# Reordering VectorE's operations, the identity matmuls and the return of PSUM banks in a fused attention and FFN kernel

## The diff under test

Four functions of VectorE are split: `fuse_math` into `fuse_gate` and `fuse_up`, `scores` into `scores` and `subtract`, `tree` into `halve1`, `halve2` and `halve3`, `weigh` into `weight` and `weigh`, each with the operations and waits it had. The loop over groups then issues them in another order, in which other operations stand between most of them and their producers. On TensorE a unit waits for the fourth of ScalarE's six operations on the unit two before, where it waited for all six. The identity matmuls of `sums` move from the head of the slot to its middle, behind the projection.

```diff
 def vector_engine(e): ...
             for t in range(NG + 3):
                 if t % 8 == 0 and t < NG:
                     maxima(t // 8)
+                fused = []
+                while n_fuse < NU and n_fuse <= slot_of(t) - 1:
+                    fused.append(n_fuse)
+                    n_fuse += 1
                 if t < NG:
-                    scores(t)
+                    scores(t)              # multiplies only
+                if 0 <= t - 1 < NG:
+                    halve1(t - 1)          # waits for a_exp of t - 1
+                if t < NG:
+                    subtract(t)
+                if 0 <= t - 1 < NG:
+                    halve2(t - 1)
+                for u in fused[:1]:
+                    fuse_gate(u)
+                if 0 <= t - 1 < NG:
+                    halve3(t - 1)
+                for u in fused[:1]:
+                    fuse_up(u)
                 for u in range(slot_of(t - 1) + 1 if t else U0, slot_of(t) + 1):
                     for ti in range(4, 16):
                         if ln_slot(ti) == u:
                             stats(ti)
-                while n_fuse < NU and n_fuse <= slot_of(t) - 1:
-                    fuse_math(n_fuse)
-                    n_fuse += 1
                 while n_fa < 60 and NU + (n_fa // 4 * 16 + 12 + n_fa % 4) // 2 + 1 <= slot_of(t):
...
-                if 0 <= t - 1 < NG:
-                    tree(t - 1)
+                for u in fused[1:]:
+                    fuse_gate(u)
+                if t >= 3:
+                    weight(t - 3)
+                for u in fused[1:]:
+                    fuse_up(u)
                 if t >= 3:
                     weigh(t - 3)

 def unit_start(u):                         # TensorE
...
                 if u >= 2:
-                    e.wait_ge(a_ffn, 6 * (u - 1))
+                    e.wait_ge(a_ffn, 6 * (u - 2) + 4)

             for u in range(NSLOT):
-                for t in GROUPS_AT[u]:
-                    if 0 <= t - 2 < NG:
-                        sums(t - 2)
                 if u < NU:
...
                         if c == 7:
                             for t in GROUPS_AT[u]:
                                 if 0 <= t - 5 < NG:
                                     project(t - 5)
+                                if 0 <= t - 2 < NG:
+                                    sums(t - 2)
...
                     down_block(2 * (u - NU))
                     for t in GROUPS_AT[u]:
                         if 0 <= t - 5 < NG:
                             project(t - 5)
+                        if 0 <= t - 2 < NG:
+                            sums(t - 2)
                     down_block(2 * (u - NU) + 1)
```

More of the change, by code:

```diff
@@ L583, in evict_q, with fuse_gate @@
                 o._wait_ge(p_q, x + 1).then_inc(v_q, 1)
-            def fuse_math(u):
+            def fuse_gate(u):
                 b, g = u % 2, u % 3
@@ L589, in fuse_math, with fuse_up @@
                                 ALU.mult)._wait_ge(a_ffn, 6 * (u + 1)).then_inc(v_fuse, 1)
+            def fuse_up(u):
+                b, g = u % 2, u % 3
+                g_v = gs[:, g * TT:(g + 1) * TT]
                 e.tensor_tensor(g_v, g_v, us[:, b * TT:(b + 1) * TT],
@@ L642, in scores @@
                     [128, 2, NE, 64])
-                m4 = smax[:, i * 128:(i + 1) * 128].rearrange(
-                    "p (i n) -> p i n", i=2).unsqueeze(2).broadcast_to([128, 2, NE, 64])
                 if t >= 6:
@@ L647, in scores, with subtract @@
                 e.tensor_tensor(ev, q4, k4, ALU.mult).then_inc(v_S, 1)
+            def subtract(t):
+                s, i = t // 8, t % 8
+                ev = E_b[:, (t % 6) * 4096:(t % 6 + 1) * 4096].rearrange("p (i e n) -> p i e n", i=2, e=NE)
+                m4 = smax[:, i * 128:(i + 1) * 128].rearrange(
+                    "p (i n) -> p i n", i=2).unsqueeze(2).broadcast_to([128, 2, NE, 64])
                 if i == 0:
@@ L650, in scores, with halve1 @@
                 e.tensor_tensor(ev, ev, m4, ALU.subtract)._wait_ge(v_S, t + 1).then_inc(v_msub, 1)
-            def tree(t):
+            def halve1(t):
                 ev = E_b[:, (t % 6) * 4096:(t % 6 + 1) * 4096].rearrange("p (i f) -> p i f", i=2)
                 l1 = zl1[:, :].rearrange("p (i f) -> p i f", i=2)
-                l2 = zl2[:, :].rearrange("p (i f) -> p i f", i=2)
-                l3 = zl3[:, (t % 2) * 512:(t % 2 + 1) * 512].rearrange("p (i f) -> p i f", i=2)
                 if t:
@@ L662, in tree, with halve2 @@
                                 ALU.add)._wait_ge(a_exp, t + 1).then_inc(v_l1, 1)
+            def halve2(t):
+                l1 = zl1[:, :].rearrange("p (i f) -> p i f", i=2)
+                l2 = zl2[:, :].rearrange("p (i f) -> p i f", i=2)
                 if t:
@@ L666, in tree, with halve3 @@
                                 ALU.add)._wait_ge(v_l1, t + 1).then_inc(v_l2, 1)
+            def halve3(t):
+                l2 = zl2[:, :].rearrange("p (i f) -> p i f", i=2)
+                l3 = zl3[:, (t % 2) * 512:(t % 2 + 1) * 512].rearrange("p (i f) -> p i f", i=2)
                 if t >= 2:
@@ L670, in tree, with weight @@
                                 ALU.add)._wait_ge(v_l2, t + 1).then_inc(v_l3, 1)
-            def weigh(t):
+            def weight(t):
                 s, i = t // 8, t % 8
                 o = (s % 2) * 4096 + 3072 + i * 128
-                ev = E_b[:, (t % 6) * 4096:(t % 6 + 1) * 4096].rearrange("p (i e n) -> p i e n", i=2, e=NE)
                 if t:
@@ L679, in weigh @@
                                 ALU.mult)._wait_ge(a_rz, 2 * (t + 1)).then_inc(v_u, 1)
+            def weigh(t):
+                ev = E_b[:, (t % 6) * 4096:(t % 6 + 1) * 4096].rearrange("p (i e n) -> p i e n", i=2, e=NE)
                 u4 = u_b[:, :].rearrange("p (i n) -> p i n", i=2).unsqueeze(2).broadcast_to([128, 2, NE, 64])
@@ L694, in vector_engine @@
                 if u >= 2:
-                    fuse_math(u - 2)
+                    fuse_gate(u - 2)
+                    fuse_up(u - 2)
                 if u < 4:
```

## The program it belongs to

```python
def _L0_attn_ref(x, Wqkv, bqkv, Wout, bout):        # x as (N, L, 32, 64)
    qkv = jnp.einsum('nlck,cki->nlci', xc, Wqkv) + bqkv
    q, k, v = jnp.split(qkv, 3, axis=-1)
    scores = jnp.einsum('nlcd,nled->nldce', q, k) / Kk ** 0.5
    attn = jax.nn.softmax(scores, axis=-1)
    ctx = jnp.einsum('nldcm,nlcd->nldm', attn, v).transpose(0, 1, 3, 2)
    out = jnp.einsum('nlck,ko->nlco', ctx, Wout) + bout

def _L0_ffn_ref(x, w_gate, w_up, w_down, s_gate, s_up, s_down):
    gate = jax.nn.silu(_qmatmul(x, w_gate, s_gate))
    up = _qmatmul(x, w_up, s_up)
    return _qmatmul(gate * up, w_down, s_down)

xn = _layernorm(x)
return x + _L0_attn_ref(xn, ...) * _silu(_L0_ffn_ref(xn, ...))
```

## Where the time went without the edit

| what | us |
| --- | --- |
| median of 3 runs | 3411.16 |
| lowest, highest | 3404.51, 3564.57 |
| profiled execution's own time | 3434.38 |
| its span, slowest core | 3432.8 |
| TensorE matmuls busy | 3167.0 (92%) |
| VectorE busy | 2875.1 (84%) |
| ScalarE busy | 2440.4 (71%) |

### Profiler output for the unedited kernel

One profiled execution on the slowest core, in us unless ns is written; L12 is line 12 of the kernel. 1 busy time (PEld: TensorE's weight loads), 2 busy tenths in 40 slices (PEclk: granted clock), 3 DMA queues, 4 the chain that ended last, 5 costly groups with the idle time before them and its releaser, 6 DMA issues.

```text
span 3432.8 us, 43107 instructions; the slowest of 8 cores (3383.1 to 3432.8 us)
## 1 busy us (share of the span) xinstructions
PE 3167.0 (92%) x14848; PEld 1339.3 (39%) x14848; DVE 2875.1 (84%) x3060; ACT 2440.4 (71%) x3025; POOL 428.9 (12%) x638
## 2 busy tenths in 40 slices
PE   7788999999899999999998999999998998999997
PEld 1333333344334334333343443434443443344443
DVE  4667778899899899898999789999986997999952
ACT  3677777888888888888888777875644564556542
POOL 0011111000000000000000000001211221121220
PEclk9989988999999999999999889999988999999999
DMA  6655665454544454444454443458869888879866
GB/s 193 218 174 180 186 189 152 105 130 101 129 111 129 111 132 114 129 108 117 111 135 112 123 109 99 113 134 253 234 186 285 235 238 281 239 225 279 241 199 212
DMA packets 241956, 579.15 MB, mean 169 GB/s; under 512 B 19664, under 2 KB 134352, under 8 KB 220752
## 3 DMA queue, kind: packets, MB, share of 16 engines
q0 software_dynamic: 91008, 391.70, 42.6%
q1 hardware_dynamic: 150736, 184.69, 17.1%
HBM read 231.88 MB, written 92.27 MB: 94 GB/s over the span
## 4 chain that ended last, share of the span: by engine, by line
PE 48%; DVE 23%; issue 13%; ACT 9%; DMA 7%; SPq 0%; DVEq 0%; POOL 0%; ACTq 0%; POOLq 0%
PE pb L779 16%; PE pb L781 15%; PE pb L807 11%; DVE E_b L647 6%; DVE zl L661 4%; DVE E_b L650 4%; DVE zl L665 2%; DMA y_fm<-fin 2%; PE pb L830 2%; DMA fin<-s_d 2%; DMA wring<-wd_pk 1%; ACT E_b L497 1%; PE pb L764 1%; ACT e L442 1%; PE pb L818 1%
## 5 line engine op out<-in xcount | busy, mean ns | idle before, releaser
L779 PE MATMUL pb<-xn,wring 128*128 128x512 bf16 x4096 | 1621.9, 396 | 32.0 <-ACT sig L457 20.8
L781 PE MATMUL pb<-xn,wring 128*128 128x512 bf16 x4096 | 1618.9, 395 | 0.0
L497 ACT ACTIVATE E_b<-E_b 128x4096 bf16<-128x4096 bf16 x256 | 924.3, 3610 | 397.2 <-DVE E_b L650 396.7
L807 PE MATMUL pb<-xn,wring 128*128 128x512 bf16 x4096 | 955.7, 392 | 20.1 <-DMA wring<-wd_pk 14.1
L779 PEld LDWEIGHTS pb<-xn,wring 128*128 128x128 bf16 x4096 | 412.1, 101 | 593.7 <-issue 234.8
L647 DVE TENSOR_TENSOR E_b<-qkv 128x4096 bf16<-128x4096 bf16 x256 | 584.9, 2285 | 31.6 <-PE pb L830 31.6
L807 PEld LDWEIGHTS pb<-xn,wring 128*128 128x128 bf16 x4096 | 399.9, 100 | 532.4 <-issue 154.1
L650 DVE TENSOR_TENSOR E_b<-E_b,smax 128x4096 bf16<-128x4096 bf16 x256 | 586.7, 2292 | 8.9
L681 DVE TENSOR_TENSOR E_b<-E_b,u_b 128x4096 bf16<-128x4096 bf16 x256 | 586.7, 2292 | 8.7
L781 PEld LDWEIGHTS pb<-xn,wring 128*128 128x128 bf16 x4096 | 412.9, 101 | 464.3 <-issue 105.2
L908 POOL DMA_DIRECT2D E_b<-E_b x256 | 225.6, 881 | 1511.6 <-DVE E_b L681 1393.0
(11 more groups left out here) (68 smaller groups left out, 1928.4 us busy)
## 6 DMA issues: line engine op xcount, KB each, us to landing
E_b<-E_b POOLq DMA_DIRECT2D x256, 512.0 KB, 5.2
wring<-wd_pk POOLq DMA_DIRECT2D x256, 512.0 KB, 5.4
wring<-wgu_pk POOLq DMA_DIRECT2D x100, 1024.0 KB, 6.0
fuse_d<-gs SPq DMA_DIRECT2D x256, 128.0 KB, 1.7
qkv<-qkv_d SPq DMA_DIRECT2D x32, 1024.0 KB, 6.8
xn<-fuse_d SPq DMA_DIRECT2D x16, 2048.0 KB, 10.7
qkv_d<-fin SPq DMA_DIRECT2D x48, 512.0 KB, 6.9
fin<-x_fm SPq DMA_DIRECT2D x64, 256.0 KB, 4.5
```

The costliest lines, as they stand in the source:

```text
L497: e.activation(ev, ev, AF.Exp)._wait_ge(v_msub, t + 1).then_inc(a_exp, 1)
L779: e.matmul(pb[2 * (u % 2)][:, 0:TT], wring[:, w + c * 128:w + (c + 1) * 128], rv, start=(c == 0), stop=(c == CH - 1))
L781: o = e.matmul(pb[2 * (u % 2) + 1][:, 0:TT], wring[:, w + (CH + c) * 128:w + (CH + c + 1) * 128], rv, start=(c == 0), stop=(c == CH - 1))
L807: o = e.matmul(pb[jj][:, 0:TT], wring[:, (b % 4) * 2048 + mi * 128:(b % 4) * 2048 + (mi + 1) * 128], xn[:, q * 8192 + mi * TT:q * 8192 + ( ...
```

## A guess before measuring

TensorE was taken to bound the kernel, with VectorE close behind. About two thirds of TensorE's 141 us of waits, 95 us, were to return: 3411 - 95 = 3316, given as 3320 us, range 3240 to 3410.

## Measured

Change in run time: -4.4%.

The changed kernel is faster: the ratio of its times to those of the kernel before is 0.9561, with a 95% interval of 0.9509 to 0.9614. Its executions took 3254.29, 3254.57, 3266.34, 3346.79 and 3614.61 us (the median that the metric takes is of the last four, 3306.57).

What follows compares the result with a forecast made beforehand.

Steps and rivals of the forecast that it cites:

- the two waits that made up the sum: TensorE's waits at the identity matmuls for the third halving, 120.2 us, and for PSUM banks, 20.8 us.
- TensorE bounds the kernel, with VectorE close behind: At 1000 us TensorE is busy 560 of 600 us, VectorE 544; late in the down projection 465 and 456 of 500.
- The identity matmuls' later place covers their stall, 120 of the 141 us that the sum was made of: TensorE's identity matmuls, some 4 us later, cover the mean 2.3 us wait for the third halving and most long ones.
- The banks' wait should nearly go: TensorE's 20.8 us wait for PSUM banks nearly goes, as ScalarE's fourth operation gives them back instead of the sixth.
- The distance from the producers saves about 0.10 us each, room for TensorE: On VectorE, some 5.4 pairs in each of 256 groups save 139 us, not itself on TensorE's path.
- Two halvings ahead of the gate hide part of the sigmoid's wait: VectorE stood 264.7 us for the sigmoid; two halvings now ahead of the gate hide part, with no size given.
- Two thirds of 141 us, and nothing for the clock: Of TensorE's 141 us of waits 95 us return, since some come back elsewhere; a higher granted clock is counted as nothing.
- The term of the clock: Fewer stalls may raise TensorE's granted clock, 0.98 and 0.97 in the stretches read; nothing was counted for it.
- The way to the slower side: the first halving ahead of the subtraction waits for the exponential: Subtraction and ScalarE's next exponential come 1.2 us later per group; if a quarter lands on the path, about 3490 us.

## Afterwards

### Why the direction held and the sum did not

**The main cause.** Most of the gain came because VectorE's halvings no longer stand behind its wait for ScalarE's sigmoid. With that one step alone, the halvings put ahead of the FFN multiplications and nothing else changed, the kernel took 3271.74 and 3273.88 us where it took 3399.72 and 3401.81 us (0.962; the whole change has 0.9561). The stage of the FFN units 29 to 256 on core 6 took 1943.3 us before, 1847.7 with that step and 1812.8 with the whole change, so the step has 95.6 of 130.5 us. In the whole change two halvings stand ahead of the first FFN multiplication of a turn and the third just behind it; all three stand ahead of the second, where 107 of the 116 us of that wait fall. No run takes the halvings' place back and leaves the rest of the change.

One turn of VectorE in the kernel before, core 6, shows it (start, duration, engine, line; L588 is the multiplication with the sigmoid, L661 to L669 are the halvings, L497 is ScalarE's exponential, L818 the identity matmuls):

```profile
1231.03 3.62 ACT L497 ACTIVATE E_b<-E_b 128x4096 bf16<-128x4096 bf16 x1 [1.47 <-DVE E_b L650]
...
1241.47 0.42 DVE L590 TENSOR_TENSOR gs<-gs,us 128x512 bf16<-128x512 bf16 x1
1243.73 0.63 ACT L457 ACTIVATE sig<-e 128x512 bf16<-128x512 f32 x1
1244.39 0.42 DVE L588 TENSOR_TENSOR gs<-gs,sig 128x512 bf16<-128x512 bf16 x1 [2.50 <-ACT sig L457]
...
1245.19 1.22 DVE L661 TENSOR_TENSOR zl<-E_b 128x2048 bf16<-128x2048 bf16 x1
...
1254.62 3.62 ACT L497 ACTIVATE E_b<-E_b 128x4096 bf16<-128x4096 bf16 x1 [1.46 <-DVE E_b L650]
...
1257.28 0.42 DVE L669 TENSOR_TENSOR zl<-zl 128x512 bf16<-128x512 bf16 x1
...
1257.96 0.38 PE L818 MATMUL pb<-zl,ident 128*128 128x128 bf16 x4 [1.79 <-DVE zl L669]
```

The exponential that the halving at 1245.19 reads had ended at 1231.03 + 3.62 = 1234.65. VectorE did nothing for 2.50 us, because the instruction in front wanted a sigmoid, and then ran the halvings. The bill comes one turn later: from the sigmoid at 1244.39 to the end of the next third halving at 1257.70 VectorE works without a gap for 13.3 us, two sets of halvings among it, and TensorE stands 1.79 us; on the way the next exponential, at 1254.62, has stood 1.46 us for its subtraction. With the halvings ahead, one set (1.22 + 0.69 + 0.42 us, about 2.4 with the gaps) falls into the time of the wait and drops out of this way, and equally out of the way from the sigmoid to the next subtraction, exponential and bank. This is read from one turn; that it is the halvings, and not just any work put ahead of the wait, is what a run with the weighing there in their stead shows: as much work (2.5 us), and 0.996 of the time. The same timeline shows that VectorE takes nothing out of turn: the ready halving stays behind the waiting multiplication. The Trainium skill says this on its page "TensorE: Matmul & The Clock Gate" (Step-by-step: what each phase is for): TensorE alone reorders among the engines. The trace agrees for VectorE, with these 2.50 us.

The forecast was 3320 us, from 3240 to 3410; 0.9561 of 3411 us is 3261 us. Direction and range held, the range with some luck: the two waits that made up the sum are not what carried the gain, and the step that carried it had no price. Point by point:

- *TensorE bounds the kernel, with VectorE close behind.* This held: TensorE is now busy for 1782.77 of 1813 us in the FFN units.
- *The identity matmuls' later place covers their stall, 120 of the 141 us that the sum was made of.* This step failed as the carrier of the sum. The stall does go (in the FFN units from 88 us to 11 with that part alone), but the kernel gains only 0.7% by it (0.9933), since the wait for PSUM banks rises from 27 to 86 us. The stall was read as a cost of its own, and it was the first of two ends of one lateness. In the down projection the later place seems even to cost: with VectorE's new order alone this stage takes 1008.7 us on core 0 and 1009 to 1026 on all cores, in the whole change 1031.5 on core 0 and 1018 to 1034 on the four undisturbed ones. The rows of the changed kernel on core 0 show what took the place of a stall at the identity matmuls of 40.9 us before:

```profile
ACT lnz L489 <- PE pb L853: 304.9, 63, 13.7
PE pb L842 <- DMA wring<-wd_pk: 41.4, 12, 7.9
```

  ScalarE waits longer for the sums (195.3 us before), and TensorE for the weights of the down projection. Why the weights come late was not tried; they are issued on GpSimd's queue behind DMAs that wait for the weighing.
- *The banks' wait should nearly go.* With the banks given back earlier alone it fell from 27.4 to 14.6 us, and the stage by 14.6 us on core 6, by the clock and not by idle time; in the whole change the wait is still 22.9 us. The fourth operation ends only some 1.3 us before the sixth (the fifth and sixth take 0.73 and 0.63).
- *The distance from the producers saves about 0.10 us each, room for TensorE.* The size of one was right (0.60 us from start to start where it was 0.72), the number of pairs too high: VectorE's busy time fell by 87 us over the kernel, where the forecast had 139, since 5.4 pairs were counted for each of the 256 groups. In the down projection there are no FFN multiplications to set between, and beside the FFN units the weight and the weighing are parted only in turns with two units. The worth was smaller still: with every producer adjacent again and the rest of the change in place the kernel still takes 0.9634 (0.9575 to 0.9693), an interval that overlaps that of the whole change. On the FFN stage it is 13.6 us.
- *Two halvings ahead of the gate hide part of the sigmoid's wait.* This is where the cause lay, in a half sentence and with no price. It was booked as VectorE's idle time. In the FFN stage that fell from 148 to 57 us with the halvings ahead alone, and to 116 us in the whole change, where VectorE is busy for 70 us less. So the length of the wait doesn't tell the worth; what counted was what stood behind it.
- *Two thirds of 141 us, and nothing for the clock.* This term was too small, and it stood on the wrong step: 95 us were forecast and the measured gain is about 150 us (4.39% of 3411), while the two parts that the 95 us were to come from, the identity matmuls' place and the banks, add only 21 to 22 us to the FFN stage once the halvings stand ahead. Of the 130 us of the FFN stage some 93 are waits of TensorE and some 38 its clock, which went from 0.98 to 1.00. The term of the clock should have been taken from the trace of before: after a stall of 2.89 us the matmuls of core 2 took 0.63 us where they take 0.38, for nearly 3 us.

```profile
1505.19 0.58 PE L779 MATMUL pb<-xn,wring 128*128 128x512 bf16 x1 [2.89 <-ACT sig L457]
...
1505.99 0.63 PE L779 MATMUL pb<-xn,wring 128*128 128x512 bf16 x1
...
1508.24 0.38 PE L779 MATMUL pb<-xn,wring 128*128 128x512 bf16 x1
```

- *The way to the slower side: the first halving ahead of the subtraction waits for the exponential.* Such waits exist, 72.6 us over the whole span of the slowest core of the changed kernel, but in the FFN stage on core 6 there is one, of 0.2 us, and ScalarE's wait for the subtraction was halved rather than raised.

The other 35 us of the FFN stage, between the halvings' move alone (1847.7) and the whole change (1812.8), divide in the runs. VectorE's new order with its distances takes 12.5 us off the halvings' move alone (1835.2), and 13.6 us where the identity matmuls and the banks are changed too (1826.4 to 1812.8). The identity matmuls' place and the banks together give 21.3 us without the distances and 22.4 with them. What stays open is how these two share their 22 us (alone they gave 27 and 15), and why the down projection loses by the later place.

### What to carry to other kernels

Where an engine that keeps its order waits for another one, look not only at how long it waits but at what stands behind the wait, was ready, and is wanted by the bounding engine: here 2.4 us of halvings moved ahead of a wait gave most of the gain, and 2.5 us of other work moved ahead of the same wait nearly nothing. A stall that the profile shows on the bounding engine can be one of several ends of the same lateness; if a change only lets that engine ask later, look for the next wait on the same producer before booking the stall as gain. And where a stall is followed by slower matmuls, price the clock from those rows as well.

### What the runs showed of the hardware

On VectorE an operation that reads the result of the one before started 0.03 us after the other's end (1511.42 + 0.69 to 1512.14 in the kernel before), and one that doesn't, 0.09 us before it (1509.26 + 0.69 to 1509.86 after). The Trainium skill's page "VectorE: DVE Perf Modes" (The DRAIN you can't avoid) has the next operation wait until the pipe is empty, and says in the same place that one which is not held starts earlier; the trace agrees with the second, and here the two cases differ by 0.12 us. For this kernel that was worth little, as told above.

TensorE's granted clock in the FFN stage on core 6 was 0.98 with 137.6 us of idle time by its records before, and 1.00 with 30.2 after. The sum of the idle time doesn't settle it: with only the banks given back earlier TensorE idled for 143.7 us, and the clock was 0.99. The page "TensorE: Matmul & The Clock Gate" of the Trainium skill (A second HAM failure mode: psum-queue depth-cycling) tells of a clock that goes back and forth between its two levels where the engine idles briefly between groups of matmuls, with a price paid in between. The trace agrees, with 91.1 us at the lower level before and 15.7 us after.
